# Three moves in the order of a fused RWKV block: the second norm's transposition, the router product, the prefix statistics

### Which function is being tuned?

```python
def block(x):                       # (4, 1024, 128)
    xn = layernorm(x)
    return x + attn(xn) + ffn(xn)

def attn(x):                        # RWKV: time mix, then channel mix
    h = ln(x, ln1_w, ln1_b); hx = shift(h)            # shift: the token before
    k, v, r = mix(h, hx, tmk) @ att_kw, mix(h, hx, tmv) @ att_vw, mix(h, hx, tmr) @ att_rw
    x = x + (sigmoid(r) * wkv(decay, first, k, v)) @ att_ow     # a scan over tokens
    h = ln(x, ln2_w, ln2_b); hx = shift(h)            # the second norm
    kk = square(relu(mix(h, hx, f_tmk) @ f_kw))       # 128 -> 512
    return x + sigmoid(mix(h, hx, f_tmr) @ f_rw) * (kk @ f_vw)

def ffn(x):                         # 8 experts, all computed, the top 2 weighted
    w = top2_weights(softmax(x @ Wr))                 # the router
    return sum(w[:, e] * (gelu(x @ W1[e] + b1[e]) @ W2[e] + b2[e]) for e in range(8))
```

### What does the change do?

On TensorE the transposition of the own tokens, block 3 of up projection 0 and block 0 of up projection 1 go ahead of the router product; block 0 of up projection 7 goes ahead of the transposition of the second norm. ScalarE takes that block's gelu ahead of the two scalings of the transposed norm. VectorE takes the statistics of the prefix ahead of the split of the router weights, and the carry column of the own tokens behind the first mix of the prefix.

```diff
--- before.py
+++ after.py
@@ -284,6 +284,10 @@
             pe.wait_ge(x_split, 2)
             for m in first:
                 mm(H[m][:], w1_hi[:, 0, m * P:(m + 1) * P], x_lo[:], start=False, stop=True).then_inc(up_done, 1)
+            pe.wait_ge(norm_zm, 1)
+            turn(A[1], z_tok, range(NT)).then_inc(zmT_ps, 1)
+            up(0, range(3, HC))
+            up(1, range(0, 1))
             pe.wait_ge(wr_split, 1)
             for n in range(NT):
                 cols = slice(n * P, (n + 1) * P)
@@ -291,10 +295,6 @@
                 last = mm(Y[1][:, 2 * n * EXP:(2 * n + 1) * EXP], x_lo[:, cols], wr_parts[:, 0:EXP],
                           start=False, stop=True)
             last.then_inc(logit_ps, 1)
-            pe.wait_ge(norm_zm, 1)
-            turn(A[1], z_tok, range(NT)).then_inc(zmT_ps, 1)
-            up(0, range(3, HC))
-            up(1, range(0, 1))
             pe.wait_ge(norm_zp, 1)
             turn(A[2], zp_tok, range(NT)).then_inc(zpT_ps, 1)
             up(1, range(1, HC))
@@ -404,8 +404,9 @@
             attention_out()
             down(4)
             up(6)
+            up(7, (0,))
             turn_h2()
-            up(7)
+            up(7, (1, 2, 3))
             down(5)
             gate_in()
             channel_in((0, 1))
@@ -507,10 +508,10 @@
             A_(w6_hi, w_sb[:, 6, 1, :], ACT.Copy).then_inc(w6_rounded, 1)
             A_(fv_hi, mats_sb[:, FV_W:FV_W + HID], ACT.Copy).then_inc(fv_rounded, 1)
             gelu(6)
+            gelu(7, range(0, 1))
             act.wait_ge(h2T_ps, 1)
             A_(h2_halo[:], A[2][:, P - 1:P], ACT.Identity, bias=vec(LN2_B), scale=vec(LN2_W))
             A_(h2[:, 1:], A[1][:], ACT.Identity, bias=vec(LN2_B), scale=vec(LN2_W)).then_inc(h2_ready, 1)
-            gelu(7, range(0, 1))
             for m in range(HC):
                 A_(g6_hi[:, m], g[:, 6 % G_BUFS, m, :], ACT.Copy).then_inc(g6_rounded, 1)
                 if m < HC - 1:
@@ -623,15 +624,15 @@
                 dve.wait_ge(x_rounded, i + 1)
                 V.tensor_tensor(x_lo[:, cols], (A[0], Y[0])[i][:, 0:2 * P], x_hi[:, cols].bitcast(f32), ALU.subtract)\
                  .then_inc(x_split, 1)
+            dve.wait_ge(x_pre_in, 16)
+            moments(xp_tok, bnp, mvp, NT)
+            step(V.tensor_scalar(column(varp[:, 0:NT]), mvp[:, :, 1:2], 1.0 + EPS, EPS * EPS, ALU.mult, ALU.add))
+            V.tensor_scalar(varp[:, NT:], mvp[:, NT - 1, 1:2], EPS, None, ALU.add).then_inc(pre_stats, 1)
             dve.wait_ge(small_in, 16)
             V.tensor_copy(wr_parts[:, 0:EXP], small_sb[:, WR:WR + EXP]).then_inc(wr_rounded, 1)
             dve.wait_ge(wr_rounded, 1)
             V.tensor_tensor(wr_parts[:, EXP:], small_sb[:, WR:WR + EXP], wr_parts[:, 0:EXP].bitcast(f32), ALU.subtract)\
              .then_inc(wr_split, 1)
-            dve.wait_ge(x_pre_in, 16)
-            moments(xp_tok, bnp, mvp, NT)
-            step(V.tensor_scalar(column(varp[:, 0:NT]), mvp[:, :, 1:2], 1.0 + EPS, EPS * EPS, ALU.mult, ALU.add))
-            V.tensor_scalar(varp[:, NT:], mvp[:, NT - 1, 1:2], EPS, None, ALU.add).then_inc(pre_stats, 1)
             split_w1(1)
             dve.wait_ge(rstd_pre, 1)
             for n in range(NT):
@@ -650,9 +651,9 @@
 
             dve.wait_ge(hp_ready, 1)
             dve.wait_ge(zero_ready, 1)
-            first = step(V.tensor_scalar(hm[:, 0:1], hp[:, TOK:], vec(CARRY), None, ALU.mult))
             after(step(V.tensor_tensor(difp[:], hp[:, 1:], hp[:, 0:TOK], ALU.subtract)))
             mix(xkp[:], difp[:], hp[:, 0:TOK], TMK).then_inc(xkp_ready, 1)
+            first = step(V.tensor_scalar(hm[:, 0:1], hp[:, TOK:], vec(CARRY), None, ALU.mult))
             dve.wait_ge(hm_ready, 1)
             after(first)
             own_dif = step(V.tensor_tensor(dif[:], hm[:, 1:], hm[:, 0:TOK], ALU.subtract))
```

### What did one profiled run look like?

One profiled execution on the slowest core, in us unless ns is written; L12 is line 12 of the kernel. 1 busy time (PEld: TensorE's weight loads), 2 busy tenths in 40 slices (PEclk: granted clock), 3 DMA queues, 4 the chain that ended last, 5 costly groups with the idle time before them and its releaser, 6 DMA issues.

```text
span 78.7 us, 1256 instructions; the slowest of 8 cores (78.4 to 78.7 us)
## 1 busy us (share of the span) xinstructions
PE 73.1 (93%) x424; PEld 58.0 (74%) x424; DVE 66.5 (84%) x173; ACT 49.8 (63%) x86; POOL 7.6 (10%) x26
## 2 busy tenths in 40 slices
PE   2989998999999999999999999998799999999970
PEld 1314896655989965799887999984689878886960
DVE  3099947996999899999999999997999949995780
ACT  1459983995974998993299980019599369560000
POOL 6220073000000070000000000034000000000000
DMA  0999999999900000000000000000001110000003
GB/s 4 226 195 298 305 308 299 349 284 347 316 27 0 0 0 0 8 0 0 0 12 0 0 0 0 0 0 0 0 23 27 35 43 14 0 4 0 0 0 133
DMA packets 4150, 6.41 MB, mean 81 GB/s; under 512 B 560, under 2 KB 1744, under 8 KB 4144
## 3 DMA queue, kind: packets, MB, share of 16 engines
q1 hardware_dynamic: 3856, 6.18, 26.6%
q10 hardware_dynamic: 288, 0.16, 0.9%
HBM read 6.06 MB, written 0.28 MB: 80 GB/s over the span
## 4 chain that ended last, share of the span: by engine, by line
issue 33%; DVE 29%; PE 22%; DMA 4%; POOL 4%; ACT 3%; POOLq 2%; DVEq 0%; ACTq 0%
PE ps_y L255 7%; DMA x_tok<-x_own 4%; DVE shared L787 3%; PE ps_h L255 2%; POOLq L39 2%; POOL rp L859 2%; POOL ed L864 2%; PE ps_a L231 2%; DVE pp L670 2%; DVE xn_tok L611 2%; DVE g_lo L782 2%; DVE z_tok L762 1%; DVE zp_tok L638 1%; PE ps_a L304 1%; PE ps_h L225 1%
## 5 line engine op out<-in xcount | busy, mean ns | idle before, releaser
L439 ACT ACTIVATE g<-ps_h,small_sb 128x512 f32<-128x512 f32 x32 | 21.3, 691 | 9.5 <-PE ps_h L227 9.1
L255 PEld LDWEIGHTS ps_y<-w_sb,g 128*128 128x128 f32 x200 | 23.4, 192 | 1.3 <-issue 1.0
L255 PE MATMUL ps_y<-w_sb,g 128*128 128x128 f32 x200 | 23.6, 275 | 0.0
L225 PE MATMUL ps_h<-x_hi,w_hi 128*128 128x512 f32 x29 | 12.3, 423 | 0.1
L227 PE MATMUL ps_h<-x_hi,w_lo 128*128 128x512 f32 x29 | 11.5, 395 | 0.0
L226 PE MATMUL ps_h<-x_lo,w_hi 128*128 128x512 f32 x29 | 11.4, 394 | 0.0
L261 PE MATMUL ps_h<-warm 128*128 128x512 bf16 x13 | 5.5, 562 | 1.7 <-DVE warm L590 1.5
L225 PEld LDWEIGHTS ps_h<-x_hi,w_hi 128*128 128x128 f32 x29 | 5.5, 188 | 1.8 <-ACT g L439 0.5
L227 PEld LDWEIGHTS ps_h<-x_hi,w_lo 128*128 128x128 f32 x29 | 5.4, 188 | 1.3
L226 PEld LDWEIGHTS ps_h<-x_lo,w_hi 128*128 128x128 f32 x29 | 5.5, 189 | 0.9
L587 DVE SCALAR_TENSOR_TENSOR acc<-ps_y,w_thrice,acc 128x128 f32<-128x128 f32 x20 | 5.6, 343 | 0.1
(11 more groups left out here) (215 smaller groups left out, 133.9 us busy)
## 6 DMA issues: line engine op xcount, KB each, us to landing
w_sb<-w SPq DMA_DIRECT2D x16, 256.0 KB, 8.1
mats_sb<-mats SPq DMA_DIRECT2D x1, 640.0 KB, 10.1
xp_tok<-x_pre SPq DMA_DIRECT2D x1, 256.0 KB, 5.3
shared<-w_rows SPq DMA_DIRECT2D x1, 256.0 KB, 9.8
b_sb<-b SPq DMA_DIRECT2D x1, 192.0 KB, 5.9
kvr_sb<-kvr SPq DMA_DIRECT2D x1, 192.0 KB, 6.0
out<-out_sb SPq DMA_DIRECT2D x1, 192.0 KB, 1.9
x_tok<-x_own ACTq DMA_DIRECT2D x1, 128.0 KB, 3.3
```

The source lines that it names most:

```text
L225: mm(dst, w_h, a_h, start=True, stop=False)
L255: last = mm(dst, g[:, e % G_BUFS, m, n * P:(n + 1) * P], w_sb[:, e, 1, m * P:(m + 1) * P], start=(m == 0), stop=(m == HC - 1))
L439: A_(g[:, e % G_BUFS, m, :], H[i % 3][:], ACT.Gelu, bias=vec(B1 + i)).then_inc(gelu_done, 1)
```

### What were the times without the change?

| what | value |
|---|---|
| time, median of three runs | 80.68 us |
| the profiled execution: its own time | 80.52 us |
| its span (slowest core) | 78.7 us |
| TensorE (PE) busy | 73.1 us, 93% |
| VectorE (DVE) busy | 66.5 us, 84% |
| ScalarE (ACT) busy | 49.8 us, 63% |
| GpSimd (POOL) busy | 7.6 us, 10% |

### Faster or slower?

New time over old: 1.096, so slower.

First measurement: 88.27 us, median of six runs (88.07 to 88.45), against 80.67 us for the kernel before (80.48 to 80.92); ratio 1.096, 95% interval 1.093 to 1.099. The number cannot be understood without one sentence: in every execution of this measurement two to six cores ran TensorE at a lowered clock, and they alone set the time.

The account below looks back on a forecast made before the run. Where the second norm is transposed, TensorE was taken as the limit, apart from one 0.78 us hole. Gains of 0.65 and 0.2 us, together 0.85 off 80.68, gave 79.83 us; range 79.4 to 80.4 us.

Parts of the forecast that it names:

- 0.65 + 0.2 = 0.85 us off 80.68: Whole kernel: 0.65 us from the second norm's transposition plus 0.2 us from the earlier prefix, giving 79.83 us.
- a late second mix: Back half: new block ends after normed tiles are ready; second mix 0.7 us late, some 0.3 reaching the end, 81.0 us; slower 0.08.
- Block of up projection 7 into the 0.78 us hole: Ahead of the second norm's transposition: the block nearly fills TensorE's idle time, later TensorE work and VectorE come 0.65 us earlier.
- Prefix earlier by a hole of 0.21 us: At the front: earlier statistics let prefix tiles be normed earlier; TensorE waited only 0.21 us for them, counted 0.2 us.
- Carry column behind the first mix: At the front on VectorE: moving the carry column behind the first mix adds no more gain.

### Why was the prediction wrong?

**What set the measured time.** Forecast were 79.83 us; 88.27 us came. The cause is TensorE's granted clock: in all seven recorded executions of that measurement, cores in pairs (0 with 1, 2 with 3, and so on) ran at a mean clock of about 0.84. The profiled one shows it fall from 1.00 to 0.81 near 12.8 us and stay there; the means of the others give 12 to 13 us by the same level, as an estimate. Such a core needed 86.4 us where its neighbours needed 77.8. The slowest core is the metric, so one pair is enough: 88.24 us with two such cores, 88.31 us with six.

**The step that failed** is the sum, "0.65 + 0.2 = 0.85 us off 80.68": 0.65 for the hole ahead of the second norm's transposition, 0.2 for the one ahead of the prefix transposition. It carried gains read at clock 1.00 to the end of the kernel as if the clock were given, and the only way to slower that it named was a late second mix. No range, rival or chance held a term for the clock, though TensorE was busy for 93% of the span and everything behind it is priced by its clock. The trace of before showed 0.999 to 1.000 on all cores and so no fall to price; what it could not show is that other executions of that same kernel take 88.6 to 88.8 us, as 3 of 44 later ones did. In place of 0.85 us off, the lowered clock put 8.6 us on (a span of 86.4 us against 77.8), and with the gain of the moves the time came out 7.6 us longer.

The Trainium skill, "TensorE: Matmul & The Clock Gate", section "Seeing it yourself", tells of a peak-current limit that takes a whole die's clock to 13/16 and holds it there while the load lasts. The 0.81 of the windows agrees in size, and the holding to the end agrees; not the whole die, since cores 2 and 3 stayed at 0.998 and 1.000 beside cores 0 and 1. The Trainium skill's advice there, to budget 1.95 GHz for sustained dense matmuls on all cores, fits the slowed cores of the first measurement; later, on two chips, 13 of 16 executions of the whole change kept 2.4 GHz.

**The moves themselves gained.** Repeated with no edit, the change took 79.87 us against 80.94 on one chip (ratio 0.988, interval 0.985 to 0.991); on another the ratio was 0.991 (0.987 to 0.995) without the 3 of 10 executions at the lower clock. The front half below is the router product late, the prefix statistics early and the carry column late; the back half is the block and the gelu of up projection 7 ahead of the second norm's transposition. Start times in one core's trace each at full clock, in us from the first product of up projection 0:

| | prefix transposition | second norm's transposition | down projection 5 | squares |
|---|---|---|---|---|
| before (core 6) | 5.27 | 47.83 | 51.23 | 57.20 |
| front half alone (core 5) | 5.12 | 47.56 | 50.96 | 56.93 |
| back half alone (core 3) | 5.24 | 47.79 | 50.49 | 56.45 |
| whole change (core 6) | 5.12 | 47.55 | 50.27 | 56.22 |

- *Block of up projection 7 into the 0.78 us hole, counted as 0.65 us:* 0.74 us at down projection 5 and 0.75 us at the squares with the back half alone, of which 0.04 us was there already at the transposition. From the transposition to down projection 5 every core took 3.40 us before and 2.70 with the back half alone, within 0.02. So the move is worth 0.70 us: the mechanism was right and a little larger than said. VectorE's wait ahead of the squares went from 1.07 to 0.50 us, so it followed with all of it.
- *Prefix earlier by a hole of 0.21 us, counted as 0.2 us:* 0.15 us at the prefix transposition with the front half alone. The median times hardly show what the front brings: ratio 0.988 with the back half alone, 0.988 and 0.991 with the whole change, each on another chip.
- *Carry column behind the first mix, counted as nothing ("adds no more"):* this step was wrong too, by 0.12 us. With the front half alone the lead grew from 0.15 us at the prefix transposition to 0.27 at the second norm's. TensorE's wait ahead of the first product of the prefix's mix (L304) is 0.18 to 0.19 us on all eight cores before and with the back half alone, and 0.06 to 0.07 on every undisturbed core with the whole change or the front half alone; with the router product or the statistics put back it stays at 0.05 to 0.07. The carry column was not tried alone, but it is the one move of the front that all kernels with the short wait share.
- *Second mix 0.7 us late, the named way to slower:* it did not come. The gelu of the new block ended at 55.90, with the transposition (55.98), and the scaling of the norm began at 56.27 on core 6 after, at 56.61 before.

**Does the change cause the fall?** This stays open. No part of the change is needed for a fall: the kernel before fell in 3 of 44 executions. The back half is not needed with the front either (the front half alone fell in 2 of 4), and the fall comes before the back half runs. The moment goes with the front, by the estimate from the means: in all 12 executions at the lower clock of kernels with the whole front it came at 11 to 13 us; in the 4 of other kernels the first pair fell at 8 to 10 us. How often it comes is not settled. With the whole front it was 7 of 7 at first, later 5 of 14 on a chip where the kernel before had 2 of 13, then 0 of 6 on another where the kernel before had 0 of 18. The kernel before had no such time in the six runs that go with the first measurement (three of them are those of the time before), which speaks for the front making it likelier there; the 7 of 7, 3 of 10 and 0 of 6 of one and the same kernel show that something besides the order of work matters at least as much; the chip is the nearest guess. Putting back the place of the router product or of the statistics gave 1 of 26, and a hole of 0.60 us ahead of the prefix transposition 0 of 10, but on chips where the whole change itself fell in none of 6 or was not run. Nor does TensorE's own work tell the cores apart: from 4 to 12 us of the first profile core 3 was busy 7.93 us and kept its clock, core 0 was busy 7.71 us and lost it. Which pattern of work sets off the fall is not shown, and which chip the first measurement used is not recorded.

### What carries over to other kernels?

Price a change with dense matmuls on all cores at two clocks: the one of the trace, and the lowered one, which here cost 8.6 us against a gain of about 1. When a time jumps far beyond every term of the sum, read the spans and clocks of all cores first: cores that kept their clock tell what the change did, and the rest what the clock took. Then repeat the unchanged kernel, and the one before, on another chip ahead of looking for the cause in the diff. Here the back half alone took 0.988 of the time before and so brought most of the gain; none of its 4 executions fell, which is too few to call it safe.

### What did the runs show of the hardware?

- The granted clock has a level at 0.81, held from its fall to the end of the execution: 73.6 us on core 0 of the first profile. It comes by pairs of cores; pairs of one execution can fall at different times (10 and 46 us, estimated from the means, in one execution of the kernel before).
- It met the same kernel in every one of 7 executions at first, later in 3 of 10 on one chip and in none of 6 on another.
- A clock at 0.81 did not stretch the rest of the kernel by 1/0.81 = 1.23: from 12.8 us to the end it took 73.6 instead of 65.0 us, 1.13 times as long. Waits explain little of this, as the products in a row stretched by less than 1.23 themselves. From one 128x512 product of an up projection to the next passed 0.26 us on core 0 and 0.23 on core 6, 1.13 times as long. The starts of the down projections' 128x128 products followed each other by 0.133 us on core 0 and 0.112 on core 6 (medians from 20 us on), 1.19 times as long; about 200 such steps make 4.3 of the 8.6 us, as an estimate. Why they stretch less than the clock is not shown. Core 0 of the kernel after, then core 6, then the slowed core 1, where the 128x128 products have a mean of 307 ns against 275 ns on a core at full clock:

```profile
13.50 0.43 PE L226 MATMUL ps_h<-x_lo,w_hi 128*128 128x512 f32 x1
13.76 0.43 PE L227 MATMUL ps_h<-x_hi,w_lo 128*128 128x512 f32 x1
```

```profile
13.51 0.39 PE L226 MATMUL ps_h<-x_lo,w_hi 128*128 128x512 f32 x1
13.74 0.40 PE L227 MATMUL ps_h<-x_hi,w_lo 128*128 128x512 f32 x1
```

```profile
L255 PE MATMUL ps_y<-w_sb,g 128*128 128x128 f32 x200 | 28.1, 307 | 0.0
```
